# Attention's batch loop turned by half a batch, norm's modulation split around head 12's exponentials, and norm's small steps on GpSimd

## The diff under test

The loop over batches 1 to 6 becomes a loop whose body is the second half of batch b and the first half of batch b + 1, on PE, DVE, ACT and POOL; SP's loop stays as it was. Batch 0, the first half of batch 1 and the second half of batch 7 are written out. In head 12 ScalarE modulates (`modulated_hi`) ahead of that head's exponentials; the copy to the high half (`shifted_hi`) stays behind the cap. VectorE's `modulated_lo` moves from head 12 to head 13, and the rotation of head 14 waits for it. The additions of epsilon and the shift move from VectorE to GpSimd, as tensor-tensor operations with constant rows.

```diff
@@ VectorE
-                        dve.wait_ge(agg_done, b + 1)
-                        nc.vector.tensor_scalar(var_eps[:, 0:TT], mean_var[:, 0:TT, 1], EPS, None, ALU.add).then_inc(var_done, 1)
-
-                    def shifts(b):
-
-                        dve.wait_ge(rstd_done, b + 1)
-                        nc.vector.scalar_tensor_tensor(shift[:], mean_var[:, 0:TT, 0], -1.0, rstd[:, 0:TT],
-                                                       ALU.mult, ALU.mult).then_inc(shift_done, 1)
...
                             elif h % HG == 2:
+                                if not first and g == 3:
+                                    dve.wait_ge(hlo_done, b)
                                 rotate(b, g + 2, Q, turn(b, h - 1))
...
-                            if not first and h == 10:
-                                shifts(b - 1)
-                            if not first and h == 3 * HG:
+                            if not first and h == 3 * HG + 1:
                                 modulated_lo(b - 1)
@@ ScalarE
                         last.then_inc(pair_free, 1)
+
+                    def shifted_hi(b, t):
+
                         act.wait_ge(pair_free, t + 1)
                         nc.scalar.activation(flat(hT_hi[:, bass.ds(b, 1), :, :].rearrange("p b k s -> p b (k s)")),
                                              flat(h32), ACT.Copy).then_inc(hhi_done, 1)
...
+                            if not first and h == 3 * HG:
+                                modulated_hi(b - 1, turn(b, h - 1), rope_no(b, g if last else g + 1, K) + 1)
                             exponents(b, h)
                             probabilities_hi(b, h)
                             if not last or h + 1 < H:
                                 cap(b, h + 1)
                             if not first and h == 3 * HG:
-                                modulated_hi(b - 1, turn(b, h - 1), rope_no(b, g if last else g + 1, K) + 1)
+                                shifted_hi(b - 1, turn(b, h - 1))
@@ GpSimd
                     def deviations(b):
 
+                        pool.wait_ge(agg_done, b + 1)
+                        nc.gpsimd.tensor_tensor(var_eps[:, 0:TT], mean_var[:, 0:TT, 1], eps_rows[:], ALU.add).then_inc(var_done, 1)
+                        nc.gpsimd.tensor_tensor(shift[:], mean_var[:, 0:TT, 0], minus_rows[:], ALU.mult).then_inc(minus_done, 1)
                         pool.wait_ge(var_done, b + 1)
                         nc.gpsimd.tensor_tensor(rstd[:, 0:TT], var_eps[:, 0:TT], neg_half[:, 0:TT], ALU.pow).then_inc(rstd_done, 1)
+                        pool.wait_ge(minus_done, b + 1)
+                        pool.wait_ge(rstd_done, b + 1)
+                        nc.gpsimd.tensor_tensor(shift[:], shift[:], rstd[:, 0:TT], ALU.mult).then_inc(shift_done, 1)
@@ PE, DVE, ACT and POOL alike (shown for PE)
-                    def batch(b, first, last=False):
-                        for h in range(H):
+                    def heads(b, which, first, last=False):
+                        for h in which:
...
-                    batch(0, True)
+                    heads(0, range(H), True)
+                    heads(1, FORE, False)
                     with pe.Fori(1, B - 1) as b:
-                        batch(b, False)
-                    batch(B - 1, False, True)
+                        heads(b, REAR, False)
+                        heads(b + 1, FORE, False)
+                    heads(B - 1, REAR, False, True)
```

More of the change, by code:

```diff
@@ L481, in adaln_block_kernel @@
             shift = sb(st, "shift", [P, TT])
+            eps_rows = sb(st, "eps_rows", [P, TT])
+            minus_rows = sb(st, "minus_rows", [P, TT])
             row_cap = sb(st, "row_cap", [P, 2, TT], F16)
@@ L495, in adaln_block_kernel @@
                 ctx_part ctx_split x_loaded x1_done x1_stored bn_done2 agg_done var_done2 rstd_done2 xhat_done2
-                h32_done2 hhi_done2 p_hi_done p_lo_done v_hi_done ct_full hlo_done2 shift_done""".split()
+                h32_done2 hhi_done2 p_hi_done p_lo_done v_hi_done ct_full hlo_done2 shift_done minus_done rows_set""".split()
             (pair_full, pair_free, rope_sum, rope_hi, rope_lo, q_stacked, k_stacked, v_ready,
@@ L499, in adaln_block_kernel @@
              ctx_part, ctx_split, x_loaded, x1_done, x1_stored, bn_done, agg_done, var_done, rstd_done, xhat_done,
-             h32_done, hhi_done, p_hi_done, p_lo_done, v_hi_done, ct_full, hlo_done, shift_done) = (sem(st, n) for n in names)
+             h32_done, hhi_done, p_hi_done, p_lo_done, v_hi_done, ct_full, hlo_done, shift_done, minus_done, rows_set) = (sem(st, n) for n in names)
             rows_out = (sem(st, "q_rows_out"), sem(st, "k_rows_out"))
             Q, K, V = 0, 1, 2
+            FORE, REAR = range(H // 2), range(H // 2, H)
             AHEAD = 5
@@ L995, in _ @@
                     weights_lo(0)
-                    shifts(B - 1)
                     weights_lo(1)
@@ L1107, in _ @@
                     modulated_hi(B - 1, turn(B, 2), rope_no(B - 1, G - 1, K) + 1)
+                    shifted_hi(B - 1, turn(B, 2))
                 @block.gpsimd
@@ L1149, in batch @@
                                 deviations(b - 1)
+                    nc.gpsimd.memset(eps_rows[:], EPS).then_inc(rows_set, 1)
+                    nc.gpsimd.memset(minus_rows[:], -1.0).then_inc(rows_set, 1)
                     nc.gpsimd.memset(v_hi[:], 1.0).then_inc(v_ready, 1)
-                    batch(0, True)
+                    pool.wait_ge(rows_set, 2)
+                    heads(0, range(H), True)
+                    heads(1, FORE, False)
                     with pool.Fori(1, B - 1) as b:
-                        batch(b, False)
-                    batch(B - 1, False, True)
+                        heads(b, REAR, False)
+                        heads(b + 1, FORE, False)
+                    heads(B - 1, REAR, False, True)
                     deviations(B - 1)
```

## The computation

```python
h = layernorm(x) * (1 + ca) + sa
q, k, v = split(h @ wqkv)             # 16 heads of 64, rotary positions on q and k
ctx = softmax(q @ k.T / 8 + causal) @ v
x = x + ga * (ctx @ wo)
h = layernorm(x) * (1 + cb) + sb
for e in range(8):
    acc += (silu(h @ Wg[e]) * (h @ Wu[e])) @ Wd[e]
x = x + gb * acc
```

## Where the time went without the edit

| | us |
|---|---|
| median of 3 runs | 3118.36 (3114.76 to 3120.59) |
| profiled execution, its time | 3121.81 |
| profiled execution, its span | 3119.6 |
| PE busy | 2908.2 (93%) |
| DVE busy | 1885.6 (60%) |
| ACT busy | 958.6 (31%) |
| POOL busy | 944.4 (30%) |

### One profiled run, no edit

How to read it: one execution, slowest core, us unless ns; L and a number is a source line. 1 busy time by engine, 2 the same in 40 slices (tenths; PEclk the granted TensorE clock), 3 DMA queues, 4 the chain that set the end, 5 groups by cost and what they waited for, 6 DMA issues and landing times.

```text
span 3119.6 us, 53197 instructions
## 1 busy us (share of the span) xinstructions
PE 2908.2 (93%) x20112; PEld 1604.0 (51%) x20112; DVE 1885.6 (60%) x3412; ACT 958.6 (31%) x1455; POOL 944.4 (30%) x682
## 2 busy tenths in 40 slices
PE   3799989889899579999999999999999999999999
PEld 3467767667667434444444444444444444444444
DVE  7666657566566356555656556656655655565656
ACT  2466555555555321111111111111111111111112
POOL 3377666676667212101201111111110210120120
PEclk8899999999999789999999999999999999999999
DMA  3333232333334020100000010010010010000002
GB/s 135 102 110 101 85 115 84 103 99 93 103 89 132 26 101 0 41 1 0 17 25 1 0 41 1 0 41 1 0 41 1 0 41 1 0 34 7 0 0 95
DMA packets 93181, 145.21 MB, mean 47 GB/s; under 512 B 6352, under 2 KB 54480, under 8 KB 92880
## 3 DMA queue, kind: packets, MB, share of 16 engines
q1 hardware_dynamic: 93008, 142.64, 14.9%
HBM read 100.67 MB, written 41.94 MB: 46 GB/s over the span
## 4 chain that ended last, share of the span: by engine, by line
PE 64%; issue 0%; DVE 0%; DVEq 0%; ACT 0%; ACTq 0%
PE bank L80 21%; PE bank L81 21%; PE bank L82 21%; DVE x_all L1404 0%; PE bank L1280 0%; DVEq L1187 0%; ACT yT L1307 0%; DVE acc L1330 0%; DVEq L1399 0%; DVEq L1404 0%; ACT silu_t L1292 0%; ACTq L1297 0%; DVEq L1401 0%; ACT L1290 0%; ACTq L1307 0%
## 5 line engine op out<-in xcount | busy, mean ns | idle before, releaser
L1288 ACT ACTIVATE silu_t<-bank,g_unscale 128x512 f32<-128x512 f32 x512 | 352.1, 688 | 1636.6 <-PE bank L82 1636.6
L1317 DVE SCALAR_TENSOR_TENSOR mid<-bank,mid_scale,silu_t 128x512 f32<-128x512 f32 x512 | 384.2, 750 | 773.7 <-PE bank L82 773.7
L1114 POOL TENSOR_TENSOR p_lo<-p,p_hi 128x1280 f16<-128x1280 f32 x128 | 341.0, 2664 | 259.8 <-ACT p_hi L1021 245.1
L80 PE MATMUL bank<-hT_hi,w_even 128*128 (+1 forms) x1024 | 389.3, 380 | 8.6 <-ACT silu_t L1292 7.6
L1322 DVE TENSOR_TENSOR mid_lo<-mid,mid_hi 128x512 f16<-128x512 f32 x512 | 384.0, 750 | 17.6
L81 PE MATMUL bank<-hT_lo,w_even 128*128 (+1 forms) x1024 | 389.3, 380 | 0.0
L82 PE MATMUL bank<-hT_hi,w_even 128*128 (+1 forms) x1024 | 389.2, 380 | 0.0
L81 PE MATMUL bank<-hT_lo,w_odd 128*128 (+1 forms) x1024 | 388.3, 379 | 0.0
L82 PE MATMUL bank<-hT_hi,w_odd 128*128 (+1 forms) x1024 | 388.3, 379 | 0.0
L80 PE MATMUL bank<-hT_hi,w_odd 128*128 (+1 forms) x1024 | 388.3, 379 | 0.0
L1320 DVE CAST mid_hi<-mid 128x512 f16<-128x512 f32 x512 | 261.3, 510 | 17.6
(11 more groups left out here) (187 smaller groups left out, 5088.6 us busy)
## 6 DMA issues: line engine op xcount, KB each, us to landing
rows<-qk_split SPq DMA_DIRECT2D x64, 512.0 KB, 3.5
w_even<-rows SPq DMA_DIRECT2D x128, 256.0 KB, 4.2
w_even<-rows SPq DMA_DIRECT2D x128, 128.0 KB, 2.6
w_f<-wg SPq DMA_DIRECT2D x10, 1024.0 KB, 5.3
w_f<-wu SPq DMA_DIRECT2D x10, 1024.0 KB, 7.7
w_f<-wd SPq DMA_DIRECT2D x10, 1024.0 KB, 9.8
x_all<-x SPq DMA_DIRECT2D x8, 512.0 KB, 9.0
x_t<-x SPq DMA_DIRECT2D x8, 512.0 KB, 6.9
```

Of the source, the lines that this page charges most:

```text
L80: nc.tensor.matmul(out, s[0], m[0], start=first, stop=False)
L1114: nc.gpsimd.tensor_tensor(p_lo[:, h % 2, :], p32[:, h % 2, :], p_hi[:, h % 2, :], ALU.subtract).then_inc(p_lo_done, 1)
L1288: nc.scalar.activation(silu_t[:, j % RING], g_bank[j % 2][:], ACT.Silu, scale=g_unscale[:, p:p + 1]).then_inc(silu_done, 1)
L1317: nc.vector.scalar_tensor_tensor(mid32[:, j % 2], u_bank[j % 2][:], mid_scale[:, p:p + 1], silu_t[:, j % RING], ALU.mult, ALU.mult).then_i ...
```

## A guess before measuring

The prediction took TensorE to bound attention, busy 109 of 118 us a batch. Head 12's 36 us, the small steps' 9 and the turned loop's 0 made 45 us off, 5 taken as given back: 3078 us, range 3058 to 3100.

## Measured

The edit hardly moved the run time (-0.32%).

| | before | changed |
|---|---|---|
| median of 7 runs, us | 3119.99 (3114.76 to 3120.62) | 3109.3 (3106.42 to 3111.33) |
| profiled execution, its time, us | 3121.81 | 3107.32 |
| profiled execution, its span, us | 3119.6 | 3105.1 |

The ratio is 0.9968, with a 95% interval of 0.9957 to 0.998: 0.3% faster, where 1.3% was forecast.

A forecast was written before the change was run, and what follows sets the result against it.

The forecast's parts named there:

- The turned loop: Jump back moved to head 8: expected to cost TensorE the same 3.5 us per seam, so 0 us, perhaps a few lost.
- The forecast's own way to the other side: Head 12's wait passes to head 13; seam after head 7 stops VectorE, 2 us more per turn: 3130 us; slower 0.06.
- Head 12: Value projection no longer waits for the modulation: 3.0 us wait plus 3.0 us clock loss, six batches, 36 us gained.
- the later exponentials: Head 12's exponentials start 1.4 us later on ScalarE: perhaps a few us lost, or the wait handed to head 13.
- The small steps: Norm's 128x4 steps move to GpSimd; TensorE waits less in heads 10 and 11: 1.3 us in seven batches, 9 us.

## Afterwards

### Why the prediction had the direction and missed the size

It forecast 3078 us (3058 to 3100) and the kernel took 3109.3, 0.3% less than before. The forecast gains came to 37.8 us, where 45 were put. Two losses ate 26.2 us of them, where the sum had set aside 5 without naming a place: 12.5 us around the jump of the turned loop, and 13.7 us behind a subtraction that VectorE now does one head later. They are the main cause, and each was reduced or removed by an experiment.

**The turned loop: the step that failed.** The prediction put the move of the jump at zero, because the jump is TensorE's own and the body is as long as before. The jump is TensorE's own, but what it waits for comes by DMA. The loop's body is 2911 instructions on TensorE in the trace. Behind each branch a packet of 16,384 bytes of instructions arrives before the next matmul starts. The Trainium skill states this in "Runtime: NRT & Kernel Launch", section "Instruction fetch mechanics": instructions come in blocks of 16 KiB, fetched in sequence, and a taken branch to a block that is not there waits for a DMA. The packets of the trace agree: 16,384 bytes, and the next matmul always behind the arrival of one.

Between heads 15 and 0 the branch fell into a lull of SyncE's transfers: the fetch of the target's block began about 1.0 us behind it, and the gap (last matmul ahead of the jump to the next one) was 3.1 to 4.2 us. Between heads 7 and 8 it falls into SyncE's load of the queries of heads 12 to 15: about 120 data packets start in each of the three us behind the branch, the fetch begins at 2.6 to 3.2 us and takes longer, and the gap is 5.6 to 6.0 us. Five jumps cost 29.0 us instead of 17.3; with what the low clock does behind them the turn costs 12.5 us. With that load, and the write of keys queued behind it, put behind the jump and nothing else changed, the fetch began at 1.0 us, the five gaps cost 18.0 us, and the kernel took 3098.6 us. With 128 instructions of padding on TensorE ahead of the loop instead, which moved the fetch of the block behind the loop's end from about 1.5 us behind the branch to about 3 us ahead of it, the five gaps still cost 25.7 us and the kernel took 3107.8. So the traffic is the main cause of the longer gap. The padding took 3.3 us off the five gaps by itself, and a run with it, the moved load and the moved subtraction had gaps of 15.6 us instead of 18.0. What it is worth on top of the moved load was not run alone.

The forecast's own way to the other side had 2 us more at this seam in each of six turns, for VectorE stopped amid the gated output. The cost was of that size, but it was not VectorE's: its work at the seam was the same when the transfers were moved and the gaps shrank.

**The moved subtraction: the second step that failed, by leaving it out.** The diff moves the low-half subtraction of hT from head 12 to head 13, and the prediction gave it no price. It had read from the trace that VectorE's small steps are held until GpSimd's long subtraction ends, and did not ask what else would meet one. In head 13 the subtraction starts 0.10 us behind GpSimd's and takes 3.59 us instead of 1.23; TensorE then waits 2.04 us in head 14, and that head took 13.7 us more in six batches. Put one operation earlier it starts first, takes 1.22 us, and the kernel takes 3094.2 us instead of 3109.3. The Trainium skill has this in "SBUF — State Buffer", section "Who interferes with whom": a VectorE instruction with two inputs in SBUF contends with a GpSimd instruction that reads SBUF, and "issue order, not op shape, decides who blocks". The trace agrees both ways: VectorE 3.59 and GpSimd 2.62 us in one order, 1.22 and 3.25 us in the other.

**Head 12: right mechanism, too large.** The modulation ahead of the exponentials took the wait away, and the low clock behind it, as forecast; the later exponentials cost nothing that TensorE sees: head 13 took 7.1 us before and after. The term was put at 36 us and measured 28.0. It was read from one batch, which was one of the two dearest: the six batches took from 9.4 to 12.2 us in head 12 before, and 6.4 after. The wait was 3.0 us in each; what differed was how long the clock was low behind it, from not at all to 6.8 us.

**The small steps: right mechanism and size, wrong count.** Put at 9 us, as 1.3 us in seven batches, they gave 9.8 in heads 10 and 11, as 1.6 us in six. They take 0.20 us each on GpSimd, and TensorE's waits in these two heads fell from 1.95 to 0.63 us a batch. Heads 10 and 11 of the last batch are as long as before.

These two gains are read from the trace, by the heads where they lie; neither part of the change was run without the other. They are not the turn's: with the loop turned back, head 12 and heads 10 and 11 took the same 38.4 and 72.9 us.

The measured terms close the sum: -28.0 - 9.8 + 12.5 + 13.7 = -11.6 us, against 11.9 us in attention's trace and 10.7 between the medians. With both losses reduced (the load behind the jump, the 128 instructions of padding, the subtraction one place earlier) the kernel took 3075.3 us. That this is close to the 3078 us forecast is in part luck: the heads around the two seams (15, 0, 7 and 8) then took 9.1 us less than in the kernel before, where the forecast had put no gain, and this makes up for the 8 us that head 12 fell short.

What stays open: with all three the clock kept 1.00 behind all five gaps, of 2.98 to 3.44 us, where with the load alone moved it fell to 0.50 behind gaps of 3.40 to 3.86 us, and in the kernel before behind gaps from 3.08 us on. So the length of the gap alone does not decide it, and what does is not shown. With the loop turned back the kernel took 3104.4 us, which the noise does not part from the changed kernel: the heads around the jump gave back 10.2 us, but in two batches the clock fell to 0.50 for 3.4 us in head 14, behind a wait of 2.0 us that left it at 1.00 in the others.

### What to carry to other kernels

Here the jump of a hardware loop waited for a fetch of instructions by DMA, and data in flight made that fetch 1.6 to 2.2 us later. So look at what the data queues do at that moment before moving the seam, and keep a large load from being in flight there. When an operation of VectorE moves, look up which GpSimd operation runs at its new time: being first or second was worth 2.4 us here, and swapping two neighbours was enough. And read a wait's price from all its turns in the trace: the clock behind it made one and the same wait cost 3.0 us in one batch and 5.8 in another.

### What the runs showed of the hardware

A jump on TensorE cost 3.0 to 3.4 us where neither data nor another block of TensorE's instructions was on its way, and up to 6.0 us behind a load of 1 MB in four transfers and a write of 0.5 MB; the fetch itself took 0.9 to 2.4 us of it. From the end of the target block's fetch to the next matmul it took 1.6 to 1.9 us in every kernel, so only the time until the fetch and the fetch itself varied. And a gap of 3.4 us came with a loss of clock behind it in one kernel (0.50 with the load alone moved) and without one in another (1.00 with all three changes).
